# Eight layers on one core: the first attention's score products two heads at a time on halves of TensorE's rows, the causal attention's input by blocks, and products that nobody reads

## The chip, the cores and the metric

The kernel runs on one core of one Trainium2 chip. The time is the device time in microseconds (us) of one execution, the median of three runs. The profile is of one more execution, recorded by the hardware profiler.

## The reference, cut to what matters

`x` holds 2048 tokens of 256 channels (32 sequences of 64). Eight layers are added to it one after the other. Three matter here.

```python
# first channel attention: heads of 8 channels, softmax over channels' positions
# q = layernorm(x), k = v = ctx_2048, seen as [batch, 8 heads' channels, length 256]
qk  = jnp.einsum('bhdq,bhdl->bhql', qh, kh) * scale
sm  = jax.nn.softmax(qk, axis=-1)
ret = jnp.einsum('bhql,bhdl->bhdq', sm, vh)
x   = x + gamma * ret

# causal attention (16 heads of 128) and a mixture of four experts on h = layernorm(x)
a = _attention(_layernorm(h, ln1_w, ln1_b), ...)   # rotary q and k, causal mask, softmax
h = h + a
x = x + h + moe(_layernorm(h, ln2_w, ln2_b))

# banded channel attention (same form as the first, |q - l| <= 64), then four more layers,
# the last of them a mixture of eight routed experts and shared ones
```

## The kernel before

The tokens lie in SBUF as 16 tiles of 128 rows. Each layer is a stage (classes Stage0, Stage1, Stage2, Stage3, Stage3Mixture, Stage4 to Stage7), written out by hand for each engine with semaphores. Between stages all engines meet at a barrier (`stage_end`).

**First channel attention (Stage0, built on ChannelAttention).** A tile has 16 heads of 8 rows each (`NH8` = 16). To keep fp32 accuracy in bf16, GpSimd splits q and k into three bf16 parts (`split`), the sync engine stores them in DRAM (`store`) and loads them back as stacks (`stack`): for each head, six combinations of parts one above the other, 6 x 8 = 48 rows, the rest of 96 rows zero. `stack` issues six loads for q and six for k, each of 8 rows x 16 heads x 256. One stack is held for each of four tiles in flight.

TensorE forms scores of a head (`score_products`, L326: two products of 96 rows x 256 columns) into one of two PSUM banks. VectorE takes each row's negated maximum (`row_maxima`, L409). After the 16 heads it splits the maxima into three bf16 parts in five operations (`split_maxima`, L419 to L427), TensorE turns them (`turn_maxima`, L377), VectorE copies them (`copy_maxima`, L434), and the sync engine sends them to DRAM (`maxima_out`, L595), waits, and reads them back as three more rows of the q stack (`maxima_in`, L600). Right behind `maxima_in` of tile t it issues the stack loads of tile t+2 (L589). TensorE then forms the scores again with rows and columns exchanged and the maxima already subtracted (`turned_products`, L345: 99 rows), into one of three banks; ScalarE takes the exponential (`exponentials`, L479); TensorE sums values and ones with it (`weighted_values`, L365, fp32, four column groups side by side). VectorE divides and adds to x (`normalise`, `scale`, `finish_vector`).

The order on TensorE is a list of steps (`STEPS`), eight to a tile, each with the scores of two heads of tile t, the sums and turned products of two heads 12 to 15 steps behind, and what a table of background tasks says. `background` starts the loading of a tile 12 steps ahead of its first step and the turning of its maxima in the step after its last. TensorE executes in this order. So the first scores of tile t+2 stand ahead of the turning of the maxima of tile t+1. At the start ScalarE clears the zero rows of the k stacks and GpSimd those of the q stacks (`clear_keys`, `clear_queries`, L507) and sets the rows of ones (`set_ones`, L510).

**Causal attention (Stage3).** VectorE normalises all 16 tiles to h (ReadyNorm, L179), then takes statistics of h and normalises again to y, in groups of four tiles (Norm, L101 to L119). ScalarE takes the roots, then scales and shifts what TensorE turned (Turned, L863, L881). Then 64 steps follow, four blocks of 512 tokens by 16 heads: project q, k and a part of v (L1958, L1950) into two alternating banks, add the bias and rotate (ScalarE L2109, VectorE L2047 and L2049, GpSimd L2169), scores, exponentials (ScalarE L2116), transposes, attended values, and the output product (L2003).

**Routing of the two mixtures.** TensorE forms gate products (L934) and the first products of the wide layer (L1093), then waits for VectorE's ranking (`turn_weights`, L944 turns the combined weights).

Of the kernel before, what the change touches and what calls it, by code (L numbers as in the profile page):

```python
# [14 lines left out]
P = 128  # L15
# [14 lines left out]
class Kit:  # L30
# [45 lines left out]
class Norm:  # L76
# [18 lines left out]
    def vector(self, e, arrives):  # L95
        k, s, n, G = self.kit, self.steps, 0, self.G
        for g in range(0, NT + G, G):
            if g < NT:
                for t in range(g, g + G):
                    arrives(e, t)  # L100
                    e.bn_stats(k.stats[:, t, :], self.src[:, t, :]).then_inc(s, 1)  # L101
                e.wait_ge(s, n + 4)
                for t in range(g, g + G):
                    e.bn_aggr(k.moments[:, t, :], k.stats[:, t, :]).then_inc(s, 1)
                e.wait_ge(s, n + 8)
                e.tensor_scalar(k.std[:, g:g + G], k.moments[:, g:g + G, 1], EPS_LN, None, ALU.add).then_inc(s, 1)
                n += 9
            if g > 0:
                h = g - G
                e.wait_ge(self.roots, g // G)  # L110
                e.reciprocal(k.rstd[:, h:h + G], k.std[:, h:h + G]).then_inc(s, 1)
                n += 1
                e.wait_ge(s, n)
                if self.gain != 1.0:
                    e.tensor_scalar(k.rstd[:, h:h + G], k.rstd[:, h:h + G], self.gain, None, ALU.mult).then_inc(s, 1)
                    n += 1
                    e.wait_ge(s, n)
                for t in range(h, h + G):
                    e.tensor_scalar(self.dst[:, t, :], self.src[:, t, :], k.moments[:, t, 0:1],  # L119
                                    k.rstd[:, t:t + 1], ALU.subtract, ALU.mult).then_inc(s, 1)  # L120
                n += G

    def scalar(self, e):
        k = self.kit
        for g in range(NT // self.G):
            part = k.std[:, g * self.G:(g + 1) * self.G]
            e.wait_ge(self.steps, self.shifted(g))
            e.activation(part, part, ACT.Sqrt).then_inc(self.roots, 1)
# [33 lines left out]
class ReadyNorm:  # L162


    def __init__(self, kit, src, dst, steps, roots):
        self.kit, self.src, self.dst, self.steps, self.roots = kit, src, dst, steps, roots
        self.taken = kit.last_moments.there()

# [4 lines left out]
    def vector(self, e, arrives):  # L173
        k = self.kit
# [48 lines left out]
HD8 = 8  # L223
# [2498 lines left out]
```

## Time and profile before

| | us |
|---|---|
| three runs | 2884.96, 2880.96, 2886.28 (median 2884.96) |
| profiled execution, device time | 2885.08 |
| its span in the profile | 2882.2 |
| TensorE busy | 2608.2 (90%) |
| VectorE busy | 1970.5 (68%) |
| ScalarE busy | 1506.3 (52%) |
| GpSimd busy | 1197.8 (42%) |

The span is what the rows of the profile cover; the device time has 2.9 us more around it. Busy shares are averages over stages with different bounds: which engine sets the pace has to be read stage by stage. The stages end at about 322, 466, 1237, 1839, 1991, 2353, 2487, 2548 and 2882 us.

### The profile page before, as it was taken

The numbers are of one execution on the slowest core, as the hardware profiler recorded it, in microseconds if no ns is written. First come the engines' busy times: TensorE is split into PE (matmuls) and PEld (weight loads), VectorE is DVE, ScalarE is ACT, GpSimd is POOL, SyncE is SP. The second block draws the span as 40 slices with busy tenths as digits, with TensorE's granted clock in tenths as the row PEclk, the third lists the DMA queues.
The fourth block names the chain that finished last, engine by engine and source line by source line (L and its number), as shares of the span: only waits on it lengthen the run. The fifth ranks groups of instructions, "written<-read, shape, count | busy, mean of one in ns | idle before, by whom it ended". The sixth has DMA issues, their size and how long they took to land.

```text
span 2882.2 us, 51678 instructions
## 1 busy us (share of the span) xinstructions
PE 2608.2 (90%) x19278; PEld 1555.1 (54%) x19278; DVE 1970.5 (68%) x4229; ACT 1506.3 (52%) x2965; POOL 1197.8 (42%) x1361
## 2 busy tenths in 40 slices
PE   5999898899999999879999999796899955799999
PEld 2555456445555455546666666564666632454557
DVE  8888425899999999765656565455677768753221
ACT  3555412599999999846666666422344436321110
POOL 6220003588888888713323232202677754000000
PEclk9999999899999999989999999898899987889999
DMA  5433100265566656440000000101433310020000
GB/s 126 76 71 65 35 0 20 36 116 113 114 115 111 113 114 114 89 143 1 1 1 1 1 1 1 43 1 26 73 66 61 63 57 1 1 86 0 8 8 15
DMA packets 379355, 150.18 MB, mean 52 GB/s; under 512 B 282881, under 2 KB 371009, under 8 KB 379009
## 3 DMA queue, kind: packets, MB, share of 16 engines
q1 hardware_dynamic: 379104, 146.89, 24.4%
q8 instruction: 152, 2.49, 0.4%
q14 instruction: 99, 0.80, 0.1%
HBM read 57.96 MB, written 15.47 MB: 25 GB/s over the span
## 4 chain that ended last, share of the span: by engine, by line
PE 62%; DVE 23%; ACT 5%; POOL 4%; issue 3%; DMA 3%; SPq 1%; POOLq 0%; DVEq 0%; ACTq 0%
PE psum L1093 11%; DVE l_mx L1663 10%; PE psum L1958 8%; PE psum L1114 7%; PE psum L365 6%; PE psum L2003 4%; PE psum L1950 4%; ACT l_probs_i L1731 3%; PE psum L345 3%; PE psum L326 3%; DVE l_nmax L409 2%; PE psum L1991 2%; PE psum L1535 2%; PE psum L1527 2%; POOL l_probs_t L1843 1%
## 5 line engine op out<-in xcount | busy, mean ns | idle before, releaser
L1663 DVE TENSOR_REDUCE l_mx<-psum 128x1 f32<-128x512 f32 x1024 | 630.4, 674 | 4.0 <-PE psum L1527 3.8
L1731 ACT ACTIVATE l_probs_i<-psum,l_mx,l_sqk 128x1024 uint8<-128x1024 f32 x512 | 611.3, 1200 | 27.6 <-PE psum L1535 25.9
L1843 POOL CAST l_probs_t<-l_probs_x 128x2048 bf16<-128x2048 uint8 x256 | 484.0, 1891 | 29.8 <-DMA l_probs_x<-l_probs_i 15.2
L479 ACT ACTIVATE l_probs<-psum 128x512 f32<-128x512 f32 (+1 forms) x512 | 250.6, 541 | 323.3 <-PE psum L345 323.3
L409 DVE TENSOR_REDUCE l_nmax<-psum 128x2 f32<-128x512 f32 (+1 forms) x512 | 293.5, 614 | 78.0 <-PE psum L329 53.8
L1548 PEld LDWEIGHTS psum<-l_v_nat,l_probs_t 128*128 128x128 bf16 x4096 | 241.8, 97 | 185.8 <-POOL l_probs_t L1843 10.5
L1093 PE MATMUL psum<-l_yT,l_up 128*128 128x512 f32 (+2 forms) x640 | 289.2, 600 | 1.0 <-DVE l_yT L888 1.0
L2109 ACT ACTIVATE l_swapped<-psum,l_cols 64x512 f32<-64x512 f32 x256 | 174.8, 683 | 207.6 <-PE psum L1958 204.4
L1548 PE MATMUL psum<-l_v_nat,l_probs_t 128*128 128x16 bf16 x4096 | 245.0, 170 | 7.2 <-POOL l_probs_t L1843 7.1
L2047 DVE SCALAR_TENSOR_TENSOR l_by_cos<-psum,l_cols,l_rope 128x512 f32<-128x512 f32 x128 | 96.1, 751 | 221.6 <-ACT l_swapped L2109 182.6
L2169 POOL TENSOR_TENSOR l_q<-l_by_cos,l_swapped 128x512 f32<-128x512 f32 x64 | 81.2, 1269 | 315.2 <-DVE l_swapped L2049 315.2
L1527 PE MATMUL psum<-l_stack0k,l_stack0q 128*128 128x512 bf16 x512 | 199.7, 391 | 12.2 <-DVE l_mx L1663 8.8
L326 PE MATMUL psum<-l_k_stack,l_q_stack 96*128 96x256 bf16 (+1 forms) x1024 | 192.5, 272 | 16.7 <-DMA l_k_stack<-l_parts_dram 9.2
L1527 PE MATMUL psum<-l_stack1k,l_stack1q 128*128 128x512 bf16 x512 | 197.9, 387 | 9.7 <-DVE l_mx L1663 8.8
L1093 PEld LDWEIGHTS psum<-l_yT,l_up 128*128 128x128 f32 (+2 forms) x640 | 119.8, 188 | 152.2 <-issue 145.9
L1535 PE MATMUL psum<-l_stack0k,l_stack0q 128*128 128x512 bf16 x512 | 195.9, 383 | 2.9 <-ACT l_probs_i L1731 1.5
L1535 PE MATMUL psum<-l_stack1k,l_stack1q 128*128 128x512 bf16 x512 | 195.3, 382 | 2.0 <-ACT l_probs_i L1731 1.4
L365 PE MATMUL psum<-l_probs,l_vtm 128*32 128x256 f32 (+1 forms) x2048 | 150.0, 364 | 9.6 <-POOL l_probs L536 9.5
L1289 ACT ACTIVATE l_act<-psum 128x512 f32<-128x512 f32 (+1 forms) x56 | 33.4, 597 | 222.6 <-PE psum L1093 222.6
L1114 PE MATMUL psum<-l_down,l_hT 128*128 128x256 f32 (+2 forms) x640 | 145.2, 384 | 0.0
L345 PE MATMUL psum<-l_q_stack,l_k_stack 99*128 99x256 bf16 (+1 forms) x1024 | 144.4, 264 | 0.0
L365 PE MATMUL psum<-l_probs,l_ones_m 128*32 128x256 f32 (+1 forms) x2048 | 143.9, 352 | 0.0
(358 smaller groups left out, 4852.8 us busy)
## 6 DMA issues: line engine op xcount, KB each, us to landing
l_q_stack<-l_parts_dram SPq DMA_DIRECT2D x192, 64.0 KB
l_k_stack<-l_parts_dram SPq DMA_DIRECT2D x192, 64.0 KB
l_probs_x<-l_probs_i SPq DMA_TRANSPOSE x256, 2.7
l_parts_dram<-l_parts0q SPq DMA_DIRECT2D x16, 192.0 KB
l_parts_dram<-l_parts0k SPq DMA_DIRECT2D x16, 192.0 KB, 2.2
l_parts_dram<-l_parts1q SPq DMA_DIRECT2D x16, 192.0 KB, 5.1
l_parts_dram<-l_parts1k SPq DMA_DIRECT2D x16, 192.0 KB
x_res<-x SPq DMA_DIRECT2D x4, 512.0 KB, 5.6
```

The source lines that it names most:

```text
L326: m = e.matmul(o, q_stack[0:MAX_ROW, j, h * P:(h + 1) * P], k_stack[0:MAX_ROW, j, l0:l0 + w], start=True, stop=self.band is None)
L365: m = e.matmul(out[32 * g:32 * g + 32, what * D + l0:what * D + l0 + w], lhs, pr[:, g % 2, h * w:(h + 1) * w], start=quad == 0 and h == 0 ...
L409: e.tensor_reduce(self.nmax[i][:, 2 * j:2 * j + 2], self.kit.bank(u % 2)[:, 0:2 * self.width].rearrange("p (h l) -> p h l", h=2), AX.X, AL ...
L479: e.activation(self.probs[m % 6][:, a, :], self.kit.bank(3 + u % 3)[:, 0:2 * w], ACT.Exp).then_inc(s.weights, 1)
L1093: m = e.matmul(o, self.ups[w][:, ch, i * P:i * P + r], self.yT[:, ch, b * BANK:(b + 1) * BANK], start=ch == 0, stop=ch == DC - 1)
L1114: m = e.matmul(self.kit.bank(6 + t % 2)[:, 0:D], self.hT[b % 2][0:self.rows[k], k, i * P:(i + 1) * P], self.down_w[0:self.rows[k], k, :], ...
L1527: e.matmul(self.kit.bank(u % MAX_RING), self.stacks[h % 2][0][0:KR, t * P:(t + 1) * P], self.stacks[h % 2][1][0:KR, b * BANK:(b + 1) * BAN ...
L1535: m = e.matmul(self.kit.bank(3 + 2 * (u % 2) + b % 2), self.stacks[h % 2][0][0:KR, t * P:(t + 1) * P], self.stacks[h % 2][1][0:KR, b * BAN ...
L1548: m = e.matmul(self.kit.bank(7)[:, t * HD:(t + 1) * HD], self.probs_t[n % RING][:, j, :], self.v_nat[:, j, h * HD:(h + 1) * HD], start=j = ...
L1663: e.tensor_reduce(self.mx[:, n % 4, b:b + 1], self.kit.bank(u % MAX_RING), AX.X, ALU.max).then_inc(s.maximum, 1)
L1731: e.activation(self.probs_i[n % RING][:, half * HALF:(half + 1) * HALF], self.kit.bank(3 + 2 * (u % 2), 2), ACT.Exp, bias=self.mx[:, n % 4 ...
L1843: e.tensor_copy(self.probs_t[n % RING].rearrange("p (c two) n -> p c two n", two=2), pairs).then_inc(s.whole, 1)
```

## The change

In Stage0 the stacks hold two heads side by side in the row direction: heads of one half of the tile in rows 0 to 47, those of the other in rows 64 to 111, with the maxima three rows behind each. `score_products` and `turned_products` issue the products of two heads in turn, each with its tile position on its own half of TensorE's rows. Scores use three banks, the turned products two; a pair of turned products waits until both exponentials of the pair before are done. `stack` issues 24 loads of 8 rows x 8 heads in place of 12, `maxima_in` two in place of one. The clearing of zero rows falls away; GpSimd sets each whole k stack to ones at its start. In both channel attentions the maxima are split in four operations instead of five.

In Stage3 only the first two groups of four tiles are normalised (and only the first block turned) ahead of the steps. Statistics and y of the later blocks come at steps 0, 5 and 9 (`Y_NORM`), their transposes and scalings at steps 3, 4, 7, 8, 11 and 12 (`Y_TURN`).

`Kit.warm` issues bf16 products of 128 x 256 whose result no one reads: around some barriers, ahead of the first scores of the banded attention (60), and ahead of the turning of the routing weights in both mixtures (18).

```diff
+    def warm(self, e, bank, n):
+        for _ in range(n):
+            e.matmul(self.bank(bank)[:, 0:D], self.ident_b, self.ones.bitcast(BF16), start=True, stop=True)
...
+    def score_product(self, e, t, j):
         if u >= 2:
             e.wait_ge(s.maximum, u - 1)
+        if u == 0 and self.band is not None:
+            self.kit.warm(e, 5, 60)
...
-        e.tensor_tensor(tmp, tmp, parts[:, 1, :], ALU.subtract).then_inc(s.max_split, 1)
-        e.wait_ge(s.max_split, n + 4)
-        e.tensor_copy(parts[:, 2, :], tmp).then_inc(s.max_split, 1)
+        e.tensor_tensor(parts[:, 2, :], tmp, parts[:, 1, :], ALU.subtract).then_inc(s.max_split, 1)
...
 class Stage0(ChannelAttention):
+    ROWS, HALF = 6 * HD8, P // 2
...
+    def score_bank(self, u):
+        return self.kit.bank((0, 1, 5)[u % 3])
+    def turned_bank(self, u):
+        return self.kit.bank(3 + u % 2)
+    def head(self, n):
+        return 4 * (0, 2, 1, 3)[n % 4] + n // 4
+    def place(self, j):
+        return self.HALF * (j // 8), j % 8
+    def score_products(self, e, t, n):
+        s, u = self.s, NH8 * t + n
+        q_stack, k_stack = self.stacks[t % N_STACK]
+        if n == 0:
+            e.wait_ge(self.stack_sem(t), 24 * DMA * (t // N_STACK + 1))
+        if u >= 2:
+            e.wait_ge(s.maximum, u - 1)
+        for h in range(2):
+            for a in range(2):
+                r0, at = self.place(self.head(n + a))
+                own = slice(r0, r0 + self.ROWS)
+                m = e.matmul(self.score_bank(u + a)[:, h * D:(h + 1) * D], q_stack[own, at, h * P:(h + 1) * P],
+                             k_stack[own, at, :], start=True, stop=True, tile_position=(r0, 0))
+                if h == 1:
+                    m.then_inc(s.scores, 1)
+    def turned_products(self, e, t, n):
...
+        u = NH8 * t + 2 * n
+        if u >= 2:
+            e.wait_ge(s.weights, u)
...
+    def stack(self, e, t):
...
+            for half in range(2):
+                for r, part in enumerate((Q_PART, K_PART)[side]):
+                    r0 = self.HALF * half + HD8 * r
+                    src = self.parts_dram[side, t, part].rearrange("(f j i) d -> f i j d", f=2, i=HD8)[half]
+                    e.dma_start(self.stacks[i][side][r0:r0 + HD8], src).then_inc(self.stack_sem(t), DMA)
+    def maxima_in(self, e, t):
+        e.wait_ge(self.max_out_sem(t), DMA * (t // 2 + 1))
+        for half in range(2):
...
     def turn_weights(self, e):
+        kit.warm(e, 7, 18)
...
+Y_NORM = {0: 2, 5: 3, 9: 4}
+Y_TURN = {3: 2, 4: 3, 7: 4, 8: 5, 11: 6, 12: 7}
...
     def tensor(self, e):
-        self.turned.tensor(e, self.y_there)
-        e.wait_ge(self.s.copies_a, NBLK * DC)
+        for n in range(DC):
+            self.turn_y(e, n)
...
+            if n in Y_TURN:
+                self.turn_y(e, Y_TURN[n])
...
         for n in range(-2, self.last + 3):
+            if n in Y_NORM:
+                group = Y_NORM[n]
+                if group < NBLK:
+                    self.ln.tiles(e, range(TPB * group, TPB * (group + 1)))
+                e.wait_ge(s.turns, DC * (group - 1))
+                self.ln1.group(e, group, self.h_there)
...
         for n in range(self.last + 3):
+            if Y_NORM.get(n, NBLK) < NBLK:
+                self.ln1.root(e, Y_NORM[n])
...
+WARM_BEFORE = {3: (5, 28), 4: (0, 30), 7: (0, 12)}
+WARM_BEHIND = {2: 50, 3: 14, 4: 36, 7: 12}
...
+                        kit.warm(e, *WARM_BEFORE.get(n, (0, 0)))
                         stage_end(e, kit, n)
+                        kit.warm(e, 7, WARM_BEHIND.get(n, 0))
```

## Rows read from the trace of the kernel before

**Rows 1.** Busy time in a stretch: us, then each engine's busy us, clock, DMA.
```profile
57.00:322.30 265.30, 256.69 (x3066) 137.48 (x3065) 214.52 (x444) 135.71 (x251) 47.44 (x88) 1.00 0.35 62
```

**Rows 2.** The same, three tiles of the first attention: sum and mean.
```profile
sum 50.66, PE 50.23 PEld 27.21 DVE 44.45 ACT 25.89 POOL 12.47; mean PE 16.74 PEld 9.07 DVE 14.82 ACT 8.63 POOL 4.16
```

**Rows 3.** Timeline, one step of the first attention: start, us, engine, line.
```profile
176.57 0.60 PE L326 MATMUL psum<-l_k_stack,l_q_stack 96*128 96x256 bf16 x4
177.10 0.64 PE L365 MATMUL psum<-l_probs,l_vtm 128*32 128x256 f32 x8
...
178.10 0.61 PE L345 MATMUL psum<-l_q_stack,l_k_stack 99*128 99x256 bf16 x4
...
178.55 0.60 PE L326 MATMUL psum<-l_k_stack,l_q_stack 96*128 96x256 bf16 x4
...
179.19 0.26 DVE L427 CAST l_nmaxp<-l_max_tmp 128x32 bf16<-128x32 f32 x1
```

**Rows 4.** Timeline, the queue that issues DMAs, one tile and the next's first.
```profile
164.60 0.32 SPq L595 DMA_DIRECT2D l_max_dram<-l_nmaxt  x1
166.06 0.27 SPq L600 DMA_DIRECT2D l_q_stack<-l_max_dram  x1
...
168.62 2.10 SPq L589 DMA_DIRECT2D l_k_stack<-l_parts_dram  x6
...
181.38 0.32 SPq L595 DMA_DIRECT2D l_max_dram<-l_nmaxt  x1
```

**Rows 5.** Busy time by the microsecond; the last two columns are DMA share and GB/s.
```profile
174.00:175.00 1.00, 1.00 (x12) 0.70 (x8) 0.62 (x2) 0.37 (x1) 0.00 (x0) 1.00 0.61 75
...
178.00:179.00 1.00, 1.00 (x12) 0.70 (x8) 0.86 (x5) 0.41 (x1) 0.00 (x0) 1.00 0.08 23
...
194.00:195.00 1.00, 1.00 (x18) 0.42 (x18) 1.00 (x2) 0.54 (x2) 0.05 (x1) 1.00 0.04 11
```

**Rows 6.** Timeline, maxima of tile 0 out and first scores of tile 2.
```profile
47.02 0.32 SPq L595 DMA_DIRECT2D l_max_dram<-l_nmaxt  x1
...
60.30 0.60 PE L326 MATMUL psum<-l_k_stack,l_q_stack 96*128 96x256 bf16 x4 [1.68 <-DMA l_k_stack<-l_parts_dram]
```

**Rows 7.** Timeline, first scores and maxima of tile 15, an exponential of the close.
```profile
280.16 0.60 PE L326 MATMUL psum<-l_k_stack,l_q_stack 96*128 96x256 bf16 x4
...
299.17 0.31 SPq L595 DMA_DIRECT2D l_max_dram<-l_nmaxt  x1
...
312.39 1.08 ACT L479 ACTIVATE l_probs<-psum 128x512 f32<-128x512 f32 x2 [0.46 <-PE psum L345]
```

**Rows 8.** Timeline, start of the first attention: four norms, first scores.
```profile
14.82 5.08 DVE L119 TENSOR_SCALAR l_y<-x_res,ln_moments,ln_rstd 128x256 f32<-128x256 f32 x4
...
31.54 1.06 PE L326 MATMUL psum<-l_k_stack,l_q_stack 96*128 96x256 bf16 x4
```

**Rows 9.** Timeline, start of the causal attention; last row: its waits (total, times, longest).
```profile
1248.36 1.38 DVE L119 TENSOR_SCALAR l_y<-l_h,ln_moments,ln_rstd 128x256 f32<-128x256 f32 x4
...
1260.74 3.78 PE L1950 MATMUL psum<-l_wv,l_yT 128*128 128x512 f32 x4 [1.06 <-ACT l_yT L881]
...
1270.74 1.98 PE L1950 MATMUL psum<-l_wv,l_yT 128*128 128x512 f32 x4 [0.68 <-DVE l_by_cos L2047]
...
1278.68 1.28 ACT L2116 ACT_TABLE_LOAD   x1
...
DVE l_by_cos L2047 <- ACT l_swapped L2109: 173.1, 57, 3.1
```

**Rows 10.** Timeline, weights turned in either mixture; first scores of the banded attention.
```profile
1873.16 1.09 PE L944 MATMUL psum<-ident_b,l3m_split 128*96 128x128 bf16 x16 [0.71 <-DVE l3m_split L1031]
...
2019.86 0.34 PE L326 MATMUL psum<-l_k_stack,l_q_stack 96*128 96x192 bf16 x1 [6.59 <-DMA l_k_stack<-l_parts_dram]
...
2579.29 1.94 PE L944 MATMUL psum<-ident_b,l_split 128*96 128x128 bf16 x16 [2.02 <-DVE l_split L1031]
...
2582.84 5.24 PE L1093 MATMUL psum<-l_yT,l_up 128*128 128x512 f32 x8
```

More of the change, by code:

```diff
@@ L95, in vector @@
     def vector(self, e, arrives):
[L96 to L111, printed above, removed]
+        for g in range(NT // self.G + 1):
+            self.group(e, g, arrives)
@@ L131, with root @@
+    def root(self, e, g):
+        part = self.kit.std[:, g * self.G:(g + 1) * self.G]
+        e.wait_ge(self.steps, self.shifted(g))
+        e.activation(part, part, ACT.Sqrt).then_inc(self.roots, 1)
 class Moments:
@@ L280, in __init__ @@
         self.vtm = [sbuf(f"{tag}_vtm{i}", [P, 2, 4, 4, 32]) for i in range(N_VT)]
[L281 to L282 removed]
+        self.stacks = self.allocate_stacks(sbuf)
         self.parts = [[sbuf(f"{tag}_parts{i}{n}", [P, 3, D], BF16) for n in "qk"] for i in range(2)]
@@ L381, in tensor @@
         e.wait_ge(self.kit.load.ident_b, 1)
+        e.wait_ge(self.kit.load.ones, 1)
         for g in STEPS:
@@ new lines, in turned_products @@
+    def turned_products(self, e, t, n):
+        s = self.s
+        q_stack, k_stack = self.stacks[t % N_STACK]
+        if n == 0:
+            if t < N_STACK:
+                e.wait_ge(s.ones_set, t + 1)
+            e.wait_ge(self.max_in_sem(t), 2 * DMA * (t // N_STACK + 1))
+        u = NH8 * t + 2 * n
+        if u >= 2:
+            e.wait_ge(s.weights, u)
+        for h in range(2):
+            for a in range(2):
+                r0, at = self.place(self.head(2 * n + a))
+                own = slice(r0, r0 + self.ROWS + 3)
+                m = e.matmul(self.turned_bank(u + a)[:, h * D:(h + 1) * D], k_stack[own, at, h * P:(h + 1) * P],
+                             q_stack[own, at, :], start=True, stop=True, tile_position=(r0, 0))
+                if h == 1:
+                    m.then_inc(s.turned_scores, 1)
@@ new lines, in maxima_in, with gpsimd @@
+    def maxima_in(self, e, t):
+        e.wait_ge(self.max_out_sem(t), DMA * (t // 2 + 1))
+        for half in range(2):
+            r0 = self.HALF * half + self.ROWS
+            src = self.max_dram[t].rearrange("a (f y) -> f a y", f=2)[half]
+            e.dma_start(self.stacks[t % N_STACK][0][r0:r0 + 3].rearrange("a j d -> a (j d)"), src
+                        ).then_inc(self.max_in_sem(t), DMA)
+    def gpsimd(self, e):
+        s = self.s
+        for i in range(N_STACK):
+            self.set_ones(e, i)
+        for v in self.vtm:
+            e.memset(v, 0.0).then_inc(s.pool_set, 1)
+        e.memset(self.ones_m, 0.0).then_inc(s.pool_set, 1)
+        e.wait_ge(s.pool_set, N_VT + 1)
+        for i in range(4):
+            e.memset(self.ones_m[:, i, i * HD8:(i + 1) * HD8], 1.0).then_inc(s.pool_set, 1)
+        for g in STEPS:
+            for kind, t, phase in self.table[g]:
+                if kind == "load":
+                    self.load_gpsimd(e, t, phase)
@@ L2137, in scalar @@
         self.ln.scalar(e)
-        self.ln1.scalar(e)
+        self.ln1.root(e, 0)
+        self.ln1.root(e, 1)
         e.wait_ge(self.s.cols_in, DMA)
-        self.turned.scalar(e)
+        for n in range(DC):
+            self.copy_y(e, n)
         e.wait_ge(self.s.zeroed, 2)
         for n in range(self.last + 3):
+            if Y_NORM.get(n, NBLK) < NBLK:
+                self.ln1.root(e, Y_NORM[n])
             if n < self.last:
```

158 lines of the change are left out of this document (116 added, 42 removed).

## The prediction

> **What bounds the kernel now.** I read the busy time by stage first [rows 1]. In the first channel attention (to 322.3 us) TensorE is busy for 257 of 265 us once it runs; in the causal attention the other engines wait for it or for each other, it for none [rows 9]. The banded attention and the two routed mixtures bear on the change only where TensorE waits at half clock, which I come to below. Inside the first attention a tile takes 16.9 us, of which TensorE is busy 16.7 and VectorE 14.8 (means over three tiles [rows 2]). By that view TensorE is the bound with VectorE 2 us behind.
>
> The timeline of one step [rows 3] splits the tile. Score pair at 176.57, weighted sums from 177.10, turned products at 178.10, next scores at 178.55: a step is 1.98 us, of it 1.0 for the sums and 0.45 + 0.53 for the eight bf16 products. Eight steps are 15.8 us, and the transposes and short waits make the rest.
>
> Then the queue that issues the DMAs [rows 4]. In each tile the maxima of tile t go out to DRAM (164.60), come back (166.06), and behind them stand the twelve loads of the stacks of tile t+2, 0.35 us apart, until 170.7. Their bytes are not done then: by the microsecond [rows 5], DMA stays at a share of 0.61 of the 16 engines and 75 GB/s at 174 and is through only at about 178.1, the moment at which the scores of tile t+2 start (178.55). So a second chain runs just under the first: maxima of t out, stacks of t+2 in, scores of t+2, maxima of t+1 out. At 60.30 it stops TensorE [rows 6], 13.3 us after the maxima went out (47.02). In the tiles of rows 4 and 5 the traffic ends 13.5 us (164.60 to 178.1) and 12.7 us (181.38 to 194.05) after that moment. I take 13.2 us as the mean. A share of 0.61 with loads queued says that only part of the engines serve a stack load.
>
> **The change, part by part.**
>
> *Products on halves.* Per step eight products become four pairs. If the two of a pair overlap fully, 0.98 us becomes about 0.5, and TensorE needs 8 x 1.5 + 1 = 13 us a tile; if not, 16. No row has two row halves in use, so the bounds are 0 and 3.8 us a tile. The nearest row is L365, where products on four column groups do overlap (16 fp32 products of 256 columns in 1.0 us [rows 3]), so I take nearly all. VectorE would be next, at 14.8 less 0.3 for the fifth operation of the split (0.26 in this tile, more in others [rows 3]), 14.5 us.
>
> *Loads.* Twelve loads of 64 KB become 24 of 32 KB, and the one load of maxima becomes two. Each still names 8 rows on its slowest dimension. Issuing: 24 x 0.35 = 8.4 us, under the 9.8 us that the bytes take: 13.2 less 1.8 to the first issue and 1.6 to a first landing (the maxima need 1.46 from issue to the issue that waits for them [rows 4]), which for 12 x 64 KB is 80 GB/s, the rate of rows 5. So the bytes set the time, at no higher rate as long as the same engines serve them. Added are 0.37 for the second maxima load and something per extra load. No row prices that; below nothing is excluded except that rows on both halves of SBUF could be written faster (I allow 1 us), above it is a full issue time of 0.35 for each of 12, 4.2 us. I take 0.03 each, 0.4 in all, since the loads already run back to back at one rate. The chain becomes 13.2 + 0.37 + 0.4 = 13.95 us.
>
> The Trainium skill, "DMA: Bandwidth & Descriptors", section "Why a DMA increments its semaphore by 16 and not by 1", says that such a load uses the largest number of engines, up to 16, that divides both slowest dimensions, and always the lowest-numbered ones: 8 here, before and after. The steady share of 0.61 agrees with few engines; were the new loads spread over all 16, the sum would be that of the first rival below.
>
> *The tile that results.* From the first scores of t+2 to the maxima of t+1 going out are 2.8 us now (178.55 to 181.38 [rows 3, 4]): scores, sums, turned products, transposes, copy. Faster products take 0.4 off: 2.4. The tile is the longest of TensorE 13, VectorE 14.5 and the chain 13.95 + 2.4 = 16.35. Against 16.92 that is 0.57 us, for the 13 tiles between the scores of tile 2 (60.3) and those of tile 15 (280.2 [rows 7]): **-7.4 us**. The gain on TensorE becomes waiting for stacks.
>
> *Start of the first attention.* GpSimd loses four memsets that stand between its splits, and VectorE, whose four norms beside them take 5.08 us where y of the causal stage takes 1.38 [rows 8, 9], gets through sooner; the first scores move from 31.5 to about 28. But stack 1 is issued behind twice as many loads and waits for its parts, which queue behind stack 0: first issue about 28.4, landing 11.7 later (13.95 less 2.2), 40.1. Its scores, 2.1 us with no sums yet beside them, let the maxima of tile 0 out at 42.2 instead of 47.0; with the longer chain the scores of tile 2 start at 56.2: **-4.1 us**.
>
> *Its end.* Tile 15 waits for no stack behind it: VectorE's 14.5 and 2.2 to turn and copy, instead of 19.0 us until its maxima go out at 299.17 [rows 7]: **-2.3**. In the close a step is 1.54 us (two exponentials of 1.08 and a wait of 0.46 for TensorE [rows 7]). With two banks in place of three the next pair waits for both exponentials: 0.3 + 0.15 + 1.08 is the same, so nothing more comes off.
>
> *Causal attention.* The first value product starts at 1260.74, after four groups of norms, all transposes and a ScalarE that scales only behind the last root [rows 9]. With one block ahead of it: a pass over four tiles is about 1.4 us, as y's [rows 9], and the small operations 0.6 a block. From 1239.4 that is norm, statistics, norm, statistics, y: 1247.8. Transposes end at 1248.9, two scalings at 1249.7; values start at 1249.8, 10.9 us earlier. The work comes back inside the steps. At step 0 norm, statistics and y of block 2 stand ahead of the rotation on VectorE (5 us from about 1255.4) and hold up the bank that the third value product waits for: it starts near 1261.2, 11.4 after the first value product instead of 10.0 (1270.74 [rows 9]), which leaves 9.5. Six groups of four fp32 transposes, an estimated 0.2 each, now lie in steps where TensorE has no idle time: 4.6 and a little for switching, 5.0. At step 5 ScalarE's root waits 3.4 us for norm and statistics and needs its table (1.28 [rows 9]); the swap of q, for which VectorE otherwise waits 173.1/57 = 3.0 us [rows 9], comes 3 to 4 late, and little covers it since the value product behind needs that bank. 9.5 - 5.0 - 3.5: **-1.0 us** (bounds -5 and +5). Step 9 fits in the 3 us that VectorE waits anyway.
>
> *Unread products.* Four bf16 products of 256 columns stand in 0.60 us at full clock [rows 3] and in 1.06 in the first tile, at half [rows 8]: 0.11 and 0.21 each. Those beside the ends of stages lie where TensorE only waits for the other engines, 12 to 50 of them, 1.3 to 5.4 us; I cost them at nothing, and a microsecond for each stage where that cover is gone. At the turning of weights 18 take 1.9 us. In the last stage they fill 2.02 us of waiting, after which the clock stood at half: 1.94 us against 1.09 for the same transposes, and 5.24 for eight fp32 products [rows 10] where four take 1.98 at full clock [rows 9]: 0.85 + 1.6: **-2.5**. In the first mixture only 0.71 us is free and the clock is full already: **+1.2**. In the banded attention 60 come where TensorE waits 6.59 us for its first stack [rows 10]; part at half clock they take 8 to 10 us, so the first scores come 1.5 to 3 later, and then run faster by about as much: **+0.5** (bounds -2 and +3). GpSimd bounds the rest of that stage, and the shorter split buys nothing.
>
> Sum: -7.4 - 4.1 - 2.3 - 1.0 - 2.5 + 1.2 + 0.5 = **-15.6 us**. The profiled execution took 2885.08 us, of it 2882.2 span, and lies 0.1 above the median of 2884.96, so the forecast is 2869.5.
>
> **Rivals.**
> 1. *The chain does not bind* (engines take the new loads in 11 us or less, for instance because both halves of SBUF are written). VectorE sets 14.5 a tile: 13 x 2.4 + 4.1 + 2.3 and the 1.8 gained elsewhere: 2846. Against it: the chain's shortest case in the rows is 12.7.
> 2. *No overlap of the halves.* TensorE keeps 16 us, the 2.8 us stay, and the chain sets 16.75: 13 x 0.17 + 3.7 + 0.5 + 1.8: 2877. The Trainium skill, "TensorEngine Tiling (Array Packing)", "Theoretical Speedup", gives up to twofold for a contraction of 64 rows or less; no row here shows it.
> 3. *Slower: the fixed cost of a load.* If half a load takes more than half the time, the extra falls on every tile. 15.6 us are used up when the tile grows by 15.6/13 = 1.2, that is at 0.1 us above my 0.03 per extra load. At 0.2 each: +0.17 x 12 = 2.0 on the tile, +26 + 2: 2898.
> 4. *Blocks inside the steps cost 8 us more* than the start gives back, as the two waits add up: 2878.
>
> **Numbers.** The forecast 0.54, whose own range is 2860 to 2880; rival 1 0.16, rival 2 0.10, rival 3 0.10, rival 4 0.10. A range of 2846 to 2890 leaves out half of rival 1, which lies about its lower end, and most of rival 3. About 0.2% (5.8 us) is what a measurement tells from no change: faster means below 2879.2. That takes nearly all of the forecast, rival 1 and half of rivals 2 and 4: 0.77; within 0.13; slower 0.10.
>
> **What would show it.** In the profile after: tiles of the first attention near 16.3 us with TensorE's busy share clearly down and a wait of the scores on the stack load in nearly every tile, 14 us after the maxima go out; rival 1 shows no such waits and VectorE near 95% busy. A step without waits should be 1.5 us, 2.0 if the halves do not overlap. The causal stage's first value product near 1250 by the old count, one late rotation at step 5. Half clock gone behind the turning of weights in the last stage alone. The prediction fails above all if the time per load is not what the rows suggest.

## The result, and the profile after

| kernel | median us | ratio to the kernel before, 95% interval |
|---|---|---|
| before | 2885.6 | |
| changed | 2840.8 (2836.0 to 2846.0) | 0.9847 (0.9826 to 0.9868) |

The change takes 45 us off, three times the 15.6 forecast, and ends below the range (2846 to 2890). The span of the profiled execution went from 2882.2 to 2838.5 us. By stage, from one barrier to the next (the moment at which VectorE reaches it), in us:

| stage | before | changed | difference | forecast |
|---|---|---|---|---|
| first channel attention | 322.4 | 296.4 | -26.0 | -13.8 |
| causal attention | 601.6 | 597.0 | -4.6 | -1.0 |
| first mixture | 152.4 | 153.1 | +0.7 | +1.2 |
| banded attention | 362.1 | 353.6 | -8.5 | +0.5 |
| stage ahead of the last | 60.8 | 59.5 | -1.3 | 0 |
| last stage | 334.1 | 329.8 | -4.3 | -2.5 |
| the three others | 1048.8 | 1049.1 | +0.3 | 0 |

The first attention of the changed kernel, to be read beside [rows 1]: the stretch, then each engine's busy us (TensorE, its weight loads, VectorE, ScalarE, GpSimd), the clock and the DMA share. TensorE went from 97% busy to 91%, VectorE stands at 90%.

```profile
57.00:272.00 215.00, 196.59 (x2780) 82.53 (x2776) 193.93 (x404) 122.02 (x225) 46.71 (x88) 0.99 0.26 75
```

The timeline of one tile in it, to be read beside [rows 3, 4] (start, us, engine, line). The eight bf16 products now take 0.54 us, from 171.57 (turned, L727) over 171.80 (scores, L708) to the sums at 172.11; before, they took 0.98. The maxima go out at 166.74 and the 24 loads are issued from 168.87 to 178.1. The next scores wait for the stack until 179.75, and 2.4 us later, at 182.15, the next maxima go out.

```profile
166.74 0.32 SPq L640 DMA_DIRECT2D l_max_dram<-l_nmaxt  x1
...
168.19 0.58 SPq L755 DMA_DIRECT2D l_q_stack<-l_max_dram  x2
...
168.87 4.40 SPq L748 DMA_DIRECT2D l_q_stack<-l_parts_dram  x12
...
171.57 0.39 PE L727 MATMUL psum<-l_q_stack,l_k_stack 51*128 51x256 bf16 x4
171.80 0.38 PE L708 MATMUL psum<-l_k_stack,l_q_stack 48*128 48x256 bf16 x4
...
172.11 0.64 PE L409 MATMUL psum<-l_probs,l_vtm 128*32 128x256 f32 x8
...
173.39 4.73 SPq L748 DMA_DIRECT2D l_k_stack<-l_parts_dram  x12
...
179.75 0.39 PE L708 MATMUL psum<-l_k_stack,l_q_stack 48*128 48x256 bf16 x4 [0.81 <-DMA l_k_stack<-l_parts_dram]
...
182.15 0.33 SPq L640 DMA_DIRECT2D l_max_dram<-l_nmaxt  x1
```

The overlap shows in the starts. Here is a tenth of a microsecond from the start of a set of turned products, in the changed kernel and then in the kernel before (TensorE's busy time and number of products come first): the two of a pair begin together, where before there was one.

```profile
171.57:171.67 0.10, 0.10 (x2) 0.10 (x4) 1.00 0.51 148
178.10:178.20 0.10, 0.10 (x1) 0.10 (x2) 1.00 0.23 67
```

The next begin 0.11 to 0.12 us later in both kernels, and the profile gives a single product 0.27 to 0.28 us in both. So products became no faster by having fewer rows; they run two at a time.

The waits of the first attention (57 to 295 us; total, times, longest) name the chain. DVE is VectorE, PE TensorE, PEld TensorE's weight loads. Rows PE and PEld of one line are the same wait, seen from the product and from its weight load.

```profile
PEld psum L708 <- DVE l_nmax L453: 12.5, 16, 0.9
DVE l_nmax L453 <- PE psum L708: 12.1, 27, 1.7
PEld psum L708 <- DMA l_k_stack<-l_parts_dram: 10.5, 9, 2.3
PE psum L708 <- DMA l_k_stack<-l_parts_dram: 8.1, 8, 2.0
```

Over the 14 stacks behind the first two, from the queue's rows and the last semaphore event of each stack:

| means, us | before | changed | forecast |
|---|---|---|---|
| maxima out to first issue | 2.03 | 2.38 | 2.2 |
| first issue to last issue | 4.03 | 8.42 | 8.4 |
| first issue to last landing | 11.12 | 10.41 | 11.75 |
| maxima out to last landing | 13.15 | 12.79 | 13.95 |
| from one tile's maxima to the next's, tiles 1 to 15 | 16.86 | 15.20 | 16.35 |

In the changed kernel the stack is complete about 1.9 us after its last issue, in 13 of the 14 tiles (3.3 in the other). The forecast of the last row is for the 13 tiles between the first scores of tiles 2 and 15; counted so, it was 15.38.

### The profile page after: what moved, and what is told of

The parts are those of the page before. It is cut to its first block, busy times and chain, and to the rows that moved or that the text cites. A ratio compares the mean times of both kernels' runs of the same rounds, so it can differ in the third digit from the quotient of the medians.

```text
span 2838.5 us, 52292 instructions
## 1 busy us (share of the span) xinstructions
PE 2560.4 (90%) x19442; PEld 1523.7 (54%) x19556; DVE 1947.7 (69%) x4198; ACT 1502.2 (53%) x2962; POOL 1187.6 (42%) x1357
## 4 chain that ended last, share of the span: by engine, by line
PE 57%; DVE 23%; ACT 5%; DMA 4%; POOL 4%; issue 4%; SPq 3%; POOLq 0%; another core or an unknown queue 0%; ACTq 0%; DVEq 0%
DVE l_mx L1810 14%; PE psum L1240 12%; PE psum L2134 8%; PE psum L1261 7%; PE psum L409 4%; PE psum L2179 4%; PE psum L2126 4%; ACT l_probs_i L1878 3%; SPq L748 2%; PE psum L2167 2%; DVE l_nmax L453 2%; PE psum L2147 1%; PE psum L388 1%; POOL l_h L2648 1%; PE psum L369 1%
## 5 line engine op out<-in xcount | busy, mean ns | idle before, releaser
L1682 PE MATMUL psum<-l_stack0k,l_stack0q 128*128 128x512 bf16 x512 | 196.0, 383 | 11.2 <-ACT l_probs_i L1878 4.1
L1682 PE MATMUL psum<-l_stack1k,l_stack1q 128*128 128x512 bf16 x511 | 193.9, 380 | 10.3 <-ACT l_probs_i L1878 3.4
L1674 PE MATMUL psum<-l_stack0k,l_stack0q 128*128 128x512 bf16 x458 | 179.0, 392 | 12.4 <-DVE l_mx L1810 8.6
L1674 PE MATMUL psum<-l_stack1k,l_stack1q 128*128 128x512 bf16 x456 | 176.5, 387 | 9.1 <-DVE l_mx L1810 8.5
L409 PE MATMUL psum<-l_probs,l_vtm 128*32 128x256 f32 (+1 forms) x2048 | 151.8, 368 | 11.5 <-POOL l_probs L581 11.1
L1261 PEld LDWEIGHTS psum<-l_down,l_hT 128*128 128x128 f32 (+2 forms) x640 | 118.8, 189 | 27.9 <-issue 13.0
L2126 PE MATMUL psum<-l_wv,l_yT 128*128 128x512 f32 x256 | 122.5, 602 | 5.2 <-DVE l_by_cos L2225 4.3
```

Source lines behind the costliest of these rows:

```text
L409: m = e.matmul(out[32 * g:32 * g + 32, what * D + l0:what * D + l0 + w], lhs, pr[:, at % 2, h * w:(h + 1) * w], start=quad == 0 and h == 0 ...
L1261: m = e.matmul(self.kit.bank(6 + t % 2)[:, 0:D], self.hT[b % 2][0:self.rows[k], k, i * P:(i + 1) * P], self.down_w[0:self.rows[k], k, :], ...
L1674: e.matmul(self.kit.bank(u % MAX_RING), self.stacks[h % 2][0][0:KR, t * P:(t + 1) * P], self.stacks[h % 2][1][0:KR, b * BANK:(b + 1) * BAN ...
L1682: m = e.matmul(self.kit.bank(3 + 2 * (u % 2) + b % 2), self.stacks[h % 2][0][0:KR, t * P:(t + 1) * P], self.stacks[h % 2][1][0:KR, b * BAN ...
L2126: last = e.matmul(self.proj_bank("v", m), self.yT[:, ch, first:first + P], self.w[2][:, ch, h * HD3:(h + 4) * HD3], start=ch == 0, stop=ch ...
```

## The experiments

Stages vary between profiles of one kernel: in three profiles of the changed one the first attention took 293.1, 296.4 and 298.3 us, the causal 597.0, 597.3 and 600.2, the last stage 329.7, 329.8 and 331.1. Below that I claim nothing from a single profile. All kernels ran in three groups, each beside the kernel before.

| kernel | median us | ratio, 95% interval |
|---|---|---|
| 1: before, four operations | 2869.9 | 0.9956 (0.9944 to 0.9969) |
| 1: changed, q loads early | 2836.3 | 0.9837 (0.9823 to 0.9851) |
| 1: before, 24 loads | 2880.4 | 0.9991 (0.9982 to 1.0000) |
| 1: changed, no unread products | 2842.8 | 0.9856 (0.9839 to 0.9873) |
| 2: changed | 2846.9 | 0.9874 (0.9857 to 0.9892) |
| 2: changed, causal stage of before | 2849.8 | 0.9887 (0.9870 to 0.9905) |
| 2: changed, heads in turn | 2852.0 | 0.9892 (0.9872 to 0.9911) |
| 2: changed, q early, copies on ScalarE | 2837.6 | 0.9847 (0.9828 to 0.9866) |
| 3: changed | 2842.0 | 0.9857 (0.9838 to 0.9875) |
| 3: changed, q loads early | 2837.3 | 0.9839 (0.9826 to 0.9852) |
| 3: changed, q early, no unread products | 2832.1 | 0.9820 (0.9807 to 0.9834) |
| 3: changed, loads from two queues | 2879.1 | 0.9990 (0.9980 to 1.0001) |

**Four operations instead of five, alone in the kernel before.**

```diff
-        e.tensor_tensor(tmp, tmp, parts[:, 1, :], ALU.subtract).then_inc(s.max_split, 1)
-        e.wait_ge(s.max_split, n + 4)
-        e.tensor_copy(parts[:, 2, :], tmp).then_inc(s.max_split, 1)
+        e.tensor_tensor(parts[:, 2, :], tmp, parts[:, 1, :], ALU.subtract).then_inc(s.max_split, 1)
```

> The kernel before with one edit: both channel attentions split their maxima in four operations instead of five. Theory A (the fifth operation stood in TensorE's way in the banded attention, where it took 0.67 us and the turning of the maxima waited for it): tiles of the banded attention go from 19.75 to 19.07 us, about 8.5 us off that stage (362.2 us before), and little in the first attention (0 to 3 us, its fifth operation took 0.26 us); the whole 8 to 11 us faster. Rival B (the prediction's: GpSimd sets the banded attention's pace, the shorter split buys nothing): that stage stays at 362 us, the whole 0 to 3 us faster.

Theory A holds, and the rival, my own, falls. The banded attention took 352.4 us instead of 362.1. The groups of ten of its tiles (2092 to 2290 us), first in the kernel before, with the waits behind them:

```profile
L427 DVE CAST l_nmaxp<-l_max_tmp 128x32 bf16<-128x32 f32 x10 | 6.7, 670 | 0.3
L425 DVE TENSOR_TENSOR l_max_tmp<-l_max_tmp,l_nmaxp 128x32 f32<-128x32 f32 x10 | 5.7, 570 | 0.3
...
PEld psum L377 <- DVE l_nmaxp L427: 8.7, 10, 0.9
PEld psum L763 <- DVE x_res L834: 9.8, 10, 1.0
```

and in this kernel:

```profile
L425 DVE TENSOR_TENSOR l_nmaxp<-l_max_tmp,l_nmaxp 128x32 bf16<-128x32 f32 x10 | 5.7, 572 | 0.3
...
PEld psum L377 <- DVE l_nmaxp L425: 1.7, 10, 0.2
PEld psum L761 <- DVE x_res L832: 9.8, 10, 1.0
...
2200.00:2219.07 19.07, 18.36 (x241) 12.76 (x241) 14.13 (x35) 8.18 (x20) 14.39 (x25) 1.00 0.38 66
```

TensorE's weight load waited 0.87 us in each tile to turn the maxima and now waits 0.17; the products themselves waited 0.64 and no longer do, and the tile goes from 19.75 to 19.07 us. So TensorE, 18.4 us busy, set this stage, and one of its two long waits in each tile hung on a cast of 128 x 32 numbers. The other, for the update of x (L834, L832 here), is as long as before (0.98 us for the weight load, 0.58 for the product) and makes most of the 0.7 us in which TensorE is still idle. In the changed kernel's first attention these operations take 0.18 to 0.19 us but for two of 64; here, beside GpSimd's masks, 0.44 to 0.67 but for one of 0.19: in the kernel before, the fourth ran from 2208.24, the mask in hand ended near 2208.8, and so did the operation. The Trainium skill, "SBUF — State Buffer", section "Who interferes with whom", says that an operation of VectorE with two SBUF inputs contends with a GpSimd instruction that reads SBUF, that a cast can contend too, and that the one that comes second is blocked until the other has ended. These durations agree; no run here took the masks away. The rows, of the kernel before:

```profile
2208.13 0.64 POOL L533 TENSOR_SCALAR_AFFINE_SELECT l_probs<-l_probs 128x512 f32<-128x512 f32 x1
2208.24 0.57 DVE L425 TENSOR_TENSOR l_max_tmp<-l_max_tmp,l_nmaxp 128x32 f32<-128x32 f32 x1
2208.84 0.64 POOL L536 TENSOR_SCALAR_AFFINE_SELECT l_probs<-l_probs 128x512 f32<-128x512 f32 x1
2208.85 0.67 DVE L427 CAST l_nmaxp<-l_max_tmp 128x32 bf16<-128x32 f32 x1
```

The kernel became 14 us faster in all, more than the 9.7 of this stage and the 1.3 of the first attention: its profile shows a last stage of 329.6 us, without the half clock of [rows 10] behind the turning of weights. The edit does not touch that stage; I come back to it.

**24 loads in the kernel before.** Only the cut of the loads changes; rows and bytes stay.

```diff
+            for half in range(self.LOADS // 12):
+                own = slice(0, NH8) if self.LOADS == 12 else slice(half * 8, half * 8 + 8)
+                for r, part in enumerate((Q_PART, K_PART)[side]):
+                    e.dma_start(self.stacks[i][side][HD8 * r:HD8 * (r + 1), own],
+                                self.parts_dram[side, t, part].rearrange("(j i) d -> i j d", i=HD8)[:, own]
+                                ).then_inc(self.stack_sem(t), DMA)
...
 class Stage0(ChannelAttention):
+
+    LOADS = 24
```

> The kernel before with each stack load of the first attention cut in two by heads: 24 loads of 32 KB into the same rows, no other edit. It tells why 24 loads landed 12.8 us after the maxima went out where I had worked out 13.95. Theory A (loads cut finer move the same bytes faster, whatever rows they write): the last landing comes 1.87 us behind the last of 24 issues, 12.0 to 12.8 us after the maxima instead of 13.15; the whole within 3 us of the kernel before, since TensorE is busy 16.7 us of a tile. Theory B (it was the rows of both halves of SBUF that made them faster): the landing stays at 13.2 us or later, up to 14, and the kernel is 0 to 12 us slower. Rival C (each extra load costs a fixed 0.2 us): landing at 15.5 us, tile 18.3, 18 us slower.

The mean landing came at 12.35 us behind the maxima, between 11.7 and 12.0 where nothing delayed the loads, nearly always 1.9 us behind the last issue. Theory A holds: it was the cut, not the rows written. Here is the queue for one tile, then two microseconds inside a stack load (the last two columns are DMA share and GB/s):

```profile
182.45 0.32 SPq L599 DMA_DIRECT2D l_max_dram<-l_nmaxt  x1
183.91 0.27 SPq L604 DMA_DIRECT2D l_q_stack<-l_max_dram  x1
...
184.28 4.11 SPq L593 DMA_DIRECT2D l_q_stack<-l_parts_dram  x12
...
188.49 4.36 SPq L593 DMA_DIRECT2D l_k_stack<-l_parts_dram  x12
...
171.00:172.00 1.00, 1.00 (x12) 0.68 (x14) 1.00 (x4) 0.70 (x2) 0.00 (x0) 1.00 0.32 94
172.00:173.00 1.00, 1.00 (x18) 0.46 (x11) 0.97 (x2) 0.39 (x1) 0.00 (x0) 1.00 0.32 93
```

In the changed kernel the same view shows the same pair of numbers:

```profile
172.00:173.00 1.00, 1.00 (x20) 0.42 (x16) 1.00 (x4) 0.95 (x2) 0.00 (x0) 1.00 0.32 89
173.00:174.00 1.00, 0.90 (x12) 0.37 (x10) 1.00 (x4) 0.39 (x2) 0.00 (x0) 1.00 0.31 92
```

The kernel before moved 75 GB/s at a share of 0.61 [rows 5]; these move about 92 at 0.32. 32 KB in 0.35 us are 94 GB/s: with small loads the rate is that of the issuing. With twelve larger loads, issued faster than they were done, the packets took 2.3 times as long per byte (0.61/75 against 0.32/92); no run tells whether the size of a load or the depth of the queue did that. A share of 0.61 is the time of 9.8 of the 16 engines, more than the eight that the prediction counted, so packets overlapped or more engines served, and the share did not tell how full they were. The Trainium skill, "DMA: Bandwidth & Descriptors", section "Rules for kernel authors", advises joining transfers under 64 KB into larger ones. These runs show the opposite for the landing of the whole, 12.35 us with 32 KB against 13.15 with 64 KB, and the measurement decides. As TensorE was busy 16.9 us of a tile in that kernel (three tiles, 17.3 us each), the time hardly moved.

**The q loads early.** They are issued right behind the tile's store, three steps earlier in the queue's order; only the k loads stay behind the maxima.

```diff
+                if kind == "load" and phase == self.store_phase:
+                    self.store(e, t)
+                    self.stack(e, t, (0, 1) if t < 2 else (0,))
+                elif kind == "maxima" and phase == 1:
+                    self.maxima_out(e, t)
+                    self.maxima_in(e, t)
+                    if t + 2 < NT:
+                        self.stack(e, t + 2, (1,))
```

> The changed kernel with the twelve q loads of each stack issued right behind the tile's store instead of behind the maxima of two tiles before; the twelve k loads stay. Theory A (the chain of maxima out, stack in, scores sets the tile at 12.8 + 2.5 = 15.3 us, because 24 issues of 0.37 us stand in it): the chain shrinks by twelve issues, 4.4 us, and VectorE sets the tile, 14.3 to 14.5 us: 8 to 13 us faster than the changed kernel. Rival B (the bytes, not the issues, set the landing, and they only start earlier to queue with others; or two banks for turned products and the other engines already hold the tile): 0 to 4 us faster.

and again in the third group, beside the changed kernel:

> The changed kernel with the q loads early, once more, beside the changed kernel itself: 6 to 9 us faster than it by the stages (289.1 against 295.9 to 298.3 us for the first attention).

> The changed kernel, the yardstick of this group: 2838 to 2848 us.

The landing moves to 8.4 and 8.5 us behind the maxima, the waits on stacks are gone, and VectorE is 95% busy:

```profile
57.00:265.00 208.00, 192.08 (x2762) 82.22 (x2750) 197.98 (x403) 121.49 (x225) 43.20 (x80) 1.00 0.26 75
```

The first attention took 289.1 us in both profiles, 4 to 9 less than in the three of the changed kernel, and the tile 14.86 us. In the third group it is 4.8 us faster than the changed kernel by medians, less than the 6 to 9 expected; the intervals overlap, so the gain is shown by the stage and only likely by the times. Theory A named the mechanism and overstated it: VectorE is 14.3 us busy in 14.86.

**Loads from two queues.** ScalarE issues the k loads, the sync engine the q loads.

```diff
+    def maxima_scalar(self, e, t):
+        if t + 2 < NT:
+            self.stack(e, t + 2, (1,))
```

> The changed kernel with the twelve k loads of each stack issued by ScalarE, at the step in which the maxima of two tiles before are copied, while the sync engine issues the twelve q loads where they were. Same loads, same bytes. Theory A (the last landing is the last of 24 issues in one queue plus 1.87 us; the bytes would be through sooner): with two queues the stack is there 9 to 10.5 us after the maxima went out instead of 12.8, and the chain no longer sets the tile, unless ScalarE, which spends time on issuing, does. Theory B (the bytes set it, and the issue only ran beside them): the landing stays at 12 to 12.8 us. Time under A: 2 to 8 us faster than the changed kernel if an issue costs ScalarE under 0.1 us, slower if it costs 0.35 us (4 us a tile).

The landing comes 8.7 us behind the maxima, again 1.9 behind the sync engine's last issue, but ScalarE had begun its issues ahead of the others, so the landing does not tell how fast the bytes could go with both queues at work. The rate by the microsecond does (DMA share and GB/s last), while both queues' loads were on their way:

```profile
186.00:187.00 1.00, 0.00 (x0) 0.00 (x0) 1.00 (x3) 0.22 (x1) 0.00 (x0) 1.00 0.44 133
187.00:188.00 1.00, 0.08 (x2) 0.08 (x4) 0.29 (x1) 0.87 (x2) 0.00 (x0) 0.95 0.45 128
```

So the same small loads go at 130 GB/s when they are issued fast enough, and the 92 of one queue is its issuing, not a limit of the transfers; per byte their packets took no longer than with one queue (0.45/128 against 0.32/92). The price is told too: an issue costs ScalarE 0.36 us. Timeline:

```profile
183.10 3.58 ACTq L753 DMA_DIRECT2D l_k_stack<-l_parts_dram  x10
...
186.78 1.08 ACT L524 ACTIVATE l_probs<-psum 128x512 f32<-128x512 f32 x2 [3.36 <-issue]
...
187.92 0.61 PE L732 MATMUL psum<-l_q_stack,l_k_stack 51*128 51x256 bf16 x4 [2.54 <-ACT l_probs L524]
```

The exponentials wait 3.4 us and TensorE for them; the tile becomes 17.9 us, the first attention 330.9, and nearly the whole gain is gone.

**Heads in turn.**

```diff
-        for h in range(2):
-            for a in range(2):
+        for a in range(2):
+            for h in range(2):
```

> The changed kernel with the four products of a pair issued head by head (both halves of one head, then both of the other) instead of alternating between the halves of TensorE's rows; same products, same places, same loads. Theory A (products on different row halves overlap only when they stand next to each other): a set of four takes 0.45 to 0.5 us as before instead of 0.32, TensorE is busy 15 to 16 us of a tile, the tile 16 us or a little more: 6 to 15 us slower. Rival B (the order does not matter, the queue of products looks far enough ahead or the shorter column of rows is itself faster): within 3 us.

The order does not matter to the overlap. Eight products from 172.96 to 173.50 are 0.54 us, as in the changed kernel, and the first tenth of a microsecond again has two of them:

```profile
172.95:173.05 0.10, 0.09 (x2) 0.10 (x4) 1.00 0.19 56
...
172.96 0.40 PE L727 MATMUL psum<-l_q_stack,l_k_stack 51*128 51x256 bf16 x4
173.18 0.39 PE L708 MATMUL psum<-l_k_stack,l_q_stack 48*128 48x256 bf16 x4
173.50 0.64 PE L409 MATMUL psum<-l_probs,l_vtm 128*32 128x256 f32 x8
```

Its median is 5.1 us above that of the changed kernel in the group, with overlapping intervals; the profile has 5 us of it in the banded attention (359.2 against 354.3), whose code is the same in both, and 1.6 in the first (299.9 against 298.3).

**The causal attention of before.** The whole class as it was, in the changed kernel.

> The changed kernel with the causal attention of the kernel before: all tiles normalised and turned ahead of the steps; the unread products around the barriers stay. Theory A (the blocks give 2 to 3 us, the unread products at the stage's start the rest of the 4.6): 2 to 3 us slower than the changed kernel. Rival B (the blocks give all 4.6): 4 to 5 us slower. Rival C (the prediction's sum, 9.5 back for 8.5): 1 us slower.

2.9 us slower, as Theory A had it, but with overlapping intervals. The causal stage took 601.9 us; in the eight profiles with blocks and unread products it took 597.0 to 600.2 (600.2 in this group's changed kernel). Without unread products it was 599.3 and 599.4 with blocks, 599.7 to 601.8 without. The gain of the blocks is small, 0 to 5 us, and no run tells more.

**No unread products.**

```diff
-        for _ in range(n):
+        for _ in range(0):
```

> The changed kernel without any of the unread products. Theory A (they are worth what the stages show: last stage 4.4, the stage ahead of it 1.3 through its end, mixture -0.6, banded attention little): 4 to 7 us slower than the changed kernel. Theory B (the banded attention's 8.6 us came from its 60 products): 12 to 15 us slower. Theory C (the prediction's terms, -2.5 + 1.2 + 0.5): 0.8 us slower.

> The changed kernel with the q loads early and without any unread product. Theory A (the unread products are worth nothing that a measurement can tell): within 2 us of the next kernel but one, which has them. Rival (they are worth the 3 to 4 us by which the profiles differ at the start of the causal attention and in the stage ahead of the last): 3 to 4 us slower than that kernel.

Without them the changed kernel takes 2842.8 us, against 2840.8, 2846.9 and 2842.0 with them, all three measured apart from it. Theories A and B fall; the 0.8 us of C is too little to be told. With the q loads early it is 5.2 us faster without them, with overlapping intervals. They gain nothing that was measured and may cost. They do what they are meant to do: the changed kernel's profiles are at half clock for 183 to 214 us, those without unread products but with the rest of the change for 229 and 249. No gain in time came with it, so it must have lain mostly where TensorE did not set the end; that is argued, not shown. The last stage took 329.3 and 329.1 us without them. Of that stage this is the timeline of the changed kernel, to be read beside [rows 10]:

```profile
2536.62 2.13 PE L67 MATMUL psum<-ones,ident_b 128*128 128x256 bf16 x18
2538.60 1.09 PE L1091 MATMUL psum<-ident_b,l_split 128*96 128x128 bf16 x16
...
2541.07 3.60 PE L1240 MATMUL psum<-l_yT,l_up 128*128 128x512 f32 x8
```

and this of the kernel before with four operations, which has none of the unread products:

```profile
2569.29 1.09 PE L942 MATMUL psum<-ident_b,l_split 128*96 128x128 bf16 x16 [0.25 <-DVE l_split L1029]
...
2571.75 3.60 PE L1091 MATMUL psum<-l_yT,l_up 128*128 128x512 f32 x8
```

The turning is as fast in it, 1.09 us, and the wide products behind it are at full clock. The half clock of [rows 10] was where it fell in that one profile. None of the 13 other profiles, four of them without unread products, shows half clock behind this turning. Behind that of the first mixture two of those four do, for 3.4 us, and none of the nine with unread products; that stage took 149.5 to 153.7 us without them and 151.8 to 153.2 with.

**The changed kernel again.**

> The changed kernel once more, as the yardstick of this group and for a second profile. Theory A (the last stage's 4.4 us came from half clock behind the turning of weights, which the profile of before happened to show and three other kernels with the same last stage did not): the last stage again 329 to 330 us. Rival (the unread products there do it): the same here, so this run alone does not tell; it tells how far stages differ between two profiles of one kernel, expected within 1 us but for stages with half clock, up to 5. Time 2838 to 2844.

It took 2846.9 us, 6 above its first median and above the 2844 expected: so much lies between groups. Its stages differ from those of the first profile by up to 3.2 us, not 1. The last stage took 331.1 us.

**The copies on ScalarE.** On top of the early q loads, `copy_maxima` and the copies of the turned values become ScalarE's.

> The changed kernel with the q loads early, as in the second experiment, and in the first attention the copies of the turned maxima and of the turned values done by ScalarE instead of VectorE. Theory A (with the loads early VectorE sets the tile, 14.3 us busy of 14.9): VectorE loses about 1.5 us a tile, the tile becomes 13.5 to 14.0 and the kernel is 10 to 18 us faster than the changed kernel, 2823 to 2831. Rival B (turned products and exponentials in two banks set 13.1 us a tile and the copies come on top of ScalarE's chain, so the wait only moves): tile 14.5 or more, 3 to 7 us faster than the changed kernel, no better than the second experiment.

2837.6 us, tile 14.68. VectorE's copies are gone, yet its busy time fell only from 198 to 192 us of the same 208, as it now waits more for TensorE (12.9 us in 39 waits against 6.1 in 19). Theory A falls, and Rival B holds in the main: no better than the early q loads alone.

The fastest of all is the changed kernel with the q loads early and no unread products, 2832.1 us (2830.1 to 2832.9), some 10 us below the changed kernel of its group, with intervals that do not meet (0.9820, at most 0.9834, against at least 0.9838).

## Why the prediction was wrong

The structure was right in the first attention and the sum was not; three terms failed. With the step in the last stage and the 1.3 us ahead of it they make up the miss, 28 us between the spans.

**The loads (12 to 13 of the 28 us by which the spans miss).** The step that failed: "So the bytes set the time, at no higher rate as long as the same engines serve them." I took the 75 to 80 GB/s of [rows 5] for a limit of the transfers. It was the rate of these large loads as they queued. In halves the loads ran at the rate of the issuing, and the stack landed 10.4 us after its first issue, not 11.75 (12.79 after the maxima, not 13.95). The sum should have been 2.2 + 23 x 0.35 + a last landing of 1.9, 12.2, with some delay on top. The rest of the chain held: 2.44 us from landing to the next maxima, where I had 2.4. The scores of tile 2 started at 55.56 us (56.2 forecast), those of tile 15 at 255.49: 13 tiles of 15.38 instead of 16.35, 12.6 us. With the close a microsecond longer than forecast and the start half a microsecond sooner, 12.2 remain for the stage.

**The start and the end of the first attention** were close. The maxima of tile 0 went out at 41.8 us (42.2 forecast). From the first scores of tile 15 to its maxima at 272.17 it was 16.7 us (VectorE's 14.5 and 2.2). The close took 24.2 us instead of 23.2: I said that two banks give the same step as three, and it became 1.62 us instead of 1.54.

**The banded attention (9 us).** The step that failed: "GpSimd bounds the rest of that stage, and the shorter split buys nothing." GpSimd was 14.4 us busy of 19.75, TensorE 18.4. The wait of TensorE on L427 stood in the view of waits, 0.87 us in each tile for the weight load and 0.64 for the product; I had read this stage by its period and by GpSimd's work. The shorter split is worth 8 to 10 us there, more than half of what I forecast for everything. The 60 unread products end the first wait 2.9 us later (first scores at 1993.04, 31.7 us into the stage, 28.9 before), as forecast, and give nothing back that shows: 352.4, 352.6 and 353.6 us without, 352.6 to 359.2 with.

**The causal attention (up to 4 us).** The start was right: the first value product came 11.0 us sooner (10.9 forecast), the third 8.8 (9.5). What comes back was too large. The attended values are 8.8 us early at step 0, 6.6 at step 3 and 4.8 from step 11 on. Each of the last four sets of four transposes cost 0.4 to 0.5 us; I had estimated 0.8. The norm of step 5 is left with about 1.2 us. The step that failed is the term 3.5 for it in "9.5 - 5.0 - 3.5":

```profile
1271.87 1.37 DVE L199 TENSOR_SCALAR l_h<-x_res,l_means,l_rstd 128x256 f32<-128x256 f32 x4
...
1273.06 1.28 ACT L140 ACT_TABLE_LOAD   x1
...
1275.21 0.20 ACT L140 ACTIVATE ln_std<-ln_std 128x4 f32<-128x4 f32 x1 [0.87 <-DVE ln_std L116]
...
1275.44 1.39 ACT L2298 ACTIVATE l_swapped<-psum,l_cols 64x512 f32<-64x512 f32 x2
...
1277.72 1.98 PE L2126 MATMUL psum<-l_wv,l_yT 128*128 128x512 f32 x4 [1.03 <-DVE l_by_cos L2225]
```

VectorE began the norm ahead of the q products, and ScalarE loaded its table beside it, so that the root waited 0.87 us, not 3.4, and the value product 1.03. I had added up what ran side by side. Between profiles this stage varies by 3 us, so the blocks are worth 0 to 5.

**The last stage (2 us, and a cause that was not one).** I gave its 2.5 us to the unread products. The stage is 4.3 shorter, and as short without them, so they are not the cause. What is stays open. One profile does not say how often the kernel before has its half clock there; if often, the edits end it by some other way, if seldom, it is no part of the 45 us. The medians lean to the first, without showing it: the kernel before with four operations is 14.0 us faster, and the two stages that its edit touches are 11.0 shorter.

**The rivals.** The first, that the chain does not bind, came nearest in time and was wrong in mechanism: TensorE waited for stacks eight times, 8.1 us in all, and only the early q loads made VectorE the bound, at 95% busy as I had written for that case. The second (no overlap) and the third (0.2 us for each extra load) are excluded by 0.54 us for eight products and by the landing. The fourth (blocks that cost 8 us more than they give) is excluded by a causal stage that became shorter. That row halves give up to twofold is what the Trainium skill, "TensorEngine Tiling (Array Packing)", section "Theoretical Speedup", says; 0.98 to 0.54 is 1.8.

## What to carry to other kernels

A rate read while transfers queue is not their limit: look at how the loads are cut, and work out the issue chain first (here issues x 0.35 us + 1.9). In a stage where one engine is over 90% busy, list each wait of that engine and what ends it; one of 0.9 us on a tiny cast was worth 8 to 10 us over the stage. A stretch at half clock in a single profile is a place in one execution, and what a remedy is worth there has to be measured without the remedy.

## What the runs showed of the hardware

- Halving 64 KB loads (8 rows each, 512-byte pieces) made the whole land sooner, 12.35 against 13.15 us, and halved the share of the DMA engines at a higher rate: 0.32 at 93 GB/s against 0.61 at 75. Issued from two queues, the small loads went at 128 to 133 GB/s (0.44 to 0.45).
- Issuing a load costs the issuing queue 0.35 to 0.37 us, on the sync engine and on ScalarE alike, and an exponential of ScalarE's waited 3.36 us for ten issues.
- Products on different row halves overlap in either order of issue: eight of 256 columns in 0.54 us, with 48 to 51 rows each.
- Operations of VectorE on 128 x 32 numbers took 0.18 to 0.19 us in the changed kernel's first attention (62 of 64) and, but for one of four or five, 0.44 to 0.67 us beside GpSimd's masks.
